# Scaling and multiplying the first experts of the second projection inside the last attention row, and gating in seven steps

**Trace summary.** One profiled execution on the slowest core, in us unless ns is written; L12 is line 12 of the kernel. 1 busy time (PEld: TensorE's weight loads), 2 busy tenths in 40 slices (PEclk: granted clock), 3 DMA queues, 4 the chain that ended last, 5 costly groups with the idle time before them and its releaser, 6 DMA issues.

```text
span 1187.5 us, 17667 instructions
## 1 busy us (share of the span) xinstructions
PE 1051.4 (89%) x6096; PEld 600.4 (51%) x6096; DVE 811.5 (68%) x2063; ACT 626.0 (53%) x1274; POOL 207.1 (17%) x302
## 2 busy tenths in 40 slices
PE   7889988789999989978999888898879899889996
PEld 3533322222223223336888665565556688666764
DVE  5788989889988888637666365756586666355442
ACT  2354566567788868852333355554433233255544
POOL 3221132510000000001000043323230000044323
PEclk9798999899999999989999899999989999899999
DMA  4000001100001000013333000010022333000000
GB/s 135 1 2 1 1 1 37 36 2 1 1 1 54 1 1 2 1 37 108 124 125 124 1 1 1 0 55 1 2 71 90 107 123 124 4 4 6 10 9 10
DMA packets 18233, 42.08 MB, mean 35 GB/s; under 512 B 3008, under 2 KB 7664, under 8 KB 18144
## 3 DMA queue, kind: packets, MB, share of 16 engines
q1 hardware_dynamic: 16160, 39.98, 9.9%
q10 hardware_dynamic: 1696, 0.56, 0.3%
q0 software_dynamic: 288, 0.41, 0.2%
HBM read 39.57 MB, written 1.31 MB: 34 GB/s over the span
## 4 chain that ended last, share of the span: by engine, by line
PE 63%; DVE 22%; ACT 8%; issue 4%; POOL 2%; DMA 0%; ACTq 0%; POOLq 0%; DVEq 0%
PE psum L1203 21%; PE psum L1072 10%; DVE m_part L1443 9%; PE psum L1281 6%; PE psum L1053 6%; PE psum L1024 4%; PE psum L1236 4%; PE psum L971 3%; PE psum L1271 3%; DVE fm L1664 2%; ACT o_sb L912 2%; ACT probs L787 2%; DVE xn L1358 1%; PE psum L1031 1%; PE psum L1020 1%
## 5 line engine op out<-in xcount | busy, mean ns | idle before, releaser
L1443 DVE TENSOR_REDUCE m_part<-psum 128x1 f32<-128x384 f32 (+4 forms) x620 | 346.2, 617 | 56.8 <-PE psum L1024 42.8
L787 ACT ACTIVATE probs<-psum 128x512 f32<-128x512 f32 x544 | 293.8, 601 | 135.5 <-PE psum L1053 107.2
L1024 PE MATMUL psum<-kT,after_q 56*128 56x128 bf16 (+3 forms) x832 | 188.5, 315 | 21.6 <-DVE m_part L1443 19.3
L1053 PE MATMUL psum<-after_q,kT 59*128 59x512 bf16 x544 | 169.7, 387 | 19.9 <-ACT probs L787 18.1
L888 ACT ACTIVATE xs_halves<-after_a 128x512 fp32r<-128x512 f32 x128 | 80.9, 632 | 151.2 <-DVE after_a L1558 85.6
L1072 PE MATMUL psum<-probs,v_ones 128*32 128x512 f32 x1088 | 147.3, 614 | 0.0
L1281 PE MATMUL psum<-w_expert_o,aoT 128*128 128x512 f32 x384 | 119.8, 426 | 23.4 <-ACT after_q L928 8.1
L1567 DVE TENSOR_TENSOR xs_halves<-after_a,xs_halves 128x512 fp32r<-128x512 f32 x128 | 89.1, 696 | 64.5 <-ACT xs_halves L888 64.5
L1203 PE MATMUL psum<-xs_halves,w_expert_q 128*128 128x512 f32 x384 | 114.4, 406 | 17.5 <-ACT xs_halves L888 17.5
L1053 PEld LDWEIGHTS psum<-after_q,kT 59*128 59x128 bf16 x544 | 41.7, 95 | 152.0 <-ACT probs L787 110.6
L685 POOL TENSOR_TENSOR qkv<-o_sb,v_ones 128x512 f32<-128x512 f32 x32 | 41.1, 1284 | 442.5 <-ACT v_ones L912 442.5
(11 more groups left out here) (219 smaller groups left out, 1238.7 us busy)
## 6 DMA issues: line engine op xcount, KB each, us to landing
rb<-rw_rows SPq DMA_DIRECT2D x43, 512.0 KB, 3.7
turn<-rw_rows SPq DMA_DIRECT2D x21, 512.0 KB, 3.7
X<-in_L_attn_a_x_dram SPq DMA_DIRECT2D x4, 256.0 KB, 6.3
out_dram<-X SPq DMA_DIRECT2D x4, 256.0 KB, 2.3
rw_rows<-rwT ACTq DMA_DIRECT2D x8, 32.0 KB, 1.6
sq_junk<-in_L_attn_b_W_U_dram POOLq DMA_DIRECT2D x1, 128.0 KB, 2.7
w_v<-in_L_attn_b_W_V_dram POOLq DMA_DIRECT2D x1, 128.0 KB, 6.0
w_qkv<-in_L_attn_a_Wq_dram ACTq DMA_DIRECT2D x1, 64.0 KB, 3.0
```

What stands on the lines that cost most here:

```text
L787: act.activation(probs[:, n % P_RING, :], st_bank(n), ACT.Exp, scale=SCALE_A).then_inc(probs_ready, 1)
L1024: last = pe.matmul(mx_bank(n)[:, w * a:w * a + w], qT[lo:lo + QK_ROWS, AT[i] % Q_RING, P * (j0 + a):P * (j0 + a) + P], kT[lo:lo + QK_ROWS, ...
L1053: last = pe.matmul(st_bank(n), kT[lo:lo + ST_ROWS, P * j:P * j + P], qT[lo:lo + ST_ROWS, AT[i] % Q_RING, w * x:w * x + w], start=True, sto ...
L1443: dve.tensor_reduce(m_part[:, j0:j0 + nj, r, piece], mx_bank(n)[:, 0:nj * nk * P].rearrange("p (a b) -> p a b", a=nj), AX_X, ALU.max).then ...
```

**Timings so far.**

| what | value |
|---|---|
| median of the timed runs | 1198.13 us |
| the profiled execution: its own time, its span | 1189.33 us, 1187.5 us |
| PE busy | 1051.4 us (89%) |
| DVE busy | 811.5 us (68%) |
| ACT busy | 626.0 us (53%) |
| POOL busy | 207.1 us (17%) |
| L1203, idle of PE before its matmuls | 17.5 us, most until ACT L888 |
| mean granted clock of TensorE | 0.966 |

**Reference program.**

```python
x = x + attn_a(layernorm(x))        # multi-query causal attention, 16 heads of 8, T = 2048, width 128
x = x + ffn(layernorm(x))           # mixture of 16 experts, the first time
x = x + attn_b(layernorm(x))        # gated linear scan over time
x = x + ffn(layernorm(x))           # the same mixture, the second time

def ffn(h):
    logits = l2norm(h) @ l2norm(sim, 0) - sigmoid(gates)
    gated  = relu(logits)
    mask   = (gated > 0), and the top 2 experts where no logit is positive
    rw     = softmax(where(mask, gated, -inf))                  # weight of each expert, per token
    q, k, v = (einsum('btc,ech,bte->bth', h, W, rw) for W in (q_proj, k_proj, v_proj))
    ao     = causal_softmax(q k^T / sqrt(128)) v                 # one head, width 128
    return einsum('bth,ehc,bte->btc', ao, o_proj, rw)
```

**Modification.** Three experts of group 0 of the second projection are scaled, split and multiplied in the last row of the first attention (tile 15 and the row after it). The second projection then begins with its fourth expert. The gating is done in seven steps in place of six: the DVE work on the logits is cut in two, and the places of all gatings change. Group 2 of layer 1 is now gated in the second quarter of the second projection and group 3 in the third quarter.

```diff
+EARLY = 3
-"gate": (1.3, 2.2, 0, 3.5, 2, 0),
+"gate": (1.3, 2.2, 0, 2, 1.5, 2, 0),
...
-        put("gate", (0, g), [("A", first + n) for n in (0, 6, 12, 18, 25, 32)])
+        put("gate", (0, g), [("A", first + n) for n in (0, 6, 12, 18, 21, 26, 32)])
-    put("gate", (0, 1), [("P", 0, 0, e) for e in (7, 8, 9, 11, 13, 15)])
+    put("gate", (0, 1), [("P", 0, 0, e) for e in (7, 8, 9, 10, 12, 13, 15)])
-            put("gate", (1, g - 2), at[2:14:2])
+            put("gate", (1, g - 2), [at[n] for n in (2, 4, 6, 8, 9, 11, 13)])
-    put("gate", (1, NG - 2), [("P", 1, 0, e) for e in (0, 3, 4, 7, 9, 11)])
-    put("gate", (1, NG - 1), [("P", 1, 1, e) for e in (1, 2, 4, 7, 9, 13)])
+    for g in (NG - 2, NG - 1):
+        put("gate", (1, g), [("P", 1, g - 1, e) for e in (0, 2, 4, 5, 7, 9, 11)])
...
# ACT, project
-                        k = xs_n(layer, g, e)
-                        act.wait_ge(xs_ready, k + 1)
...
+                        if (layer, n) != (1, 0) or e >= EARLY:
+                            scaled_high(xs_n(layer, g, e))
# ACT, expert_attention
+                        if (layer, i) == (0, NT - 1):
+                            for e in range(EARLY - 1):
+                                scaled_high(xs_n(1, GROUPS[1][0], e))
                         if i:
                             scale_outputs(stage, layer, i - 1, 3)
...
                 aoT_copy(stage, NT - 1)
+                if layer == 0:
+                    scaled_high(xs_n(1, GROUPS[1][0], EARLY - 1))
# PE, project
-                        if n or e >= LAG:
+                        if n or e >= (LAG + EARLY if layer else LAG):
                             project_expert(layer, *steps[E * n + e - LAG])
# PE, row
+                early = (layer, i) == (0, NT)
+                if early:
+                    project_expert(1, GROUPS[1][0], 0)
                 if i == NT:
                     turn_output(stage, layer, i - 1)
+                if early:
+                    project_expert(1, GROUPS[1][0], 1)
                 for kind, c in row_steps(i):
+                    if early and c == 2:
+                        project_expert(1, GROUPS[1][0], 2)
# DVE, the gating
-                after(dve.tensor_copy(top_nof[:, :, :], top_no[:, :, 0:2]))
+                dve.tensor_copy(top_nof[:, :, :], top_no[:, :, 0:2]).then_inc(top_ready, 1)
+
+            def gate_mask(layer, g):
+                eg = [P, GT, E]
+                dve.wait_ge(top_ready, nth(layer, g) + 1)
# DVE, project
+                        if (layer, n) == (1, 0) and e < EARLY:
+                            continue
                         scale_tile(layer, g, e)
-                        if n or e:
+                        if n or e > (EARLY if layer else 0):
                             scaled_low(k - 1)
# DVE, expert_attention
+                        early = (layer, i) == (0, NT - 1)
+                        if early:
+                            scale_tile(1, GROUPS[1][0], 0)
+                            scale_tile(1, GROUPS[1][0], 1)
                         if i:
                             sum_experts(stage, layer, i - 1, 2)
+                        if early:
+                            scaled_low(k)
+                            scaled_low(k + 1)
                         attend_f(layer, i)
+                        if early:
+                            scale_tile(1, GROUPS[1][0], 2)
...
                     sum_experts(stage, layer, NT - 1, c)
+                    if (layer, c) == (0, 0):
+                        scaled_low(xs_n(1, GROUPS[1][0], EARLY - 1))
```

More of the change, by code:

```diff
@@ L127 @@
 SLOTS = HB * NT * (NT + 1) // 2
-STEP_WORK = {"prep": (1.3, 1.2, 0, .6, 2.5, 0, 0, 0, 0, 0), "gate": (1.3, 2.2, 0, 3.5, 2, 0),
+STEP_WORK = {"prep": (1.3, 1.2, 0, .6, 2.5, 0, 0, 0, 0, 0), "gate": (1.3, 2.2, 0, 2, 1.5, 2, 0),
              "finish": (0, .4, 0, .5), "sim": (.2, .2, .5, 1)}
@@ L260, in of_step @@
             stage = FFN_STAGE[at[0]]
-            kind = {2: "xT", 3: "logit", 5: "rT"}.get(step)
+            kind = {2: "xT", 3: "logit", 6: "rT"}.get(step)
             return [(kind, stage, at[1])] if kind else []
@@ L516, in hybrid_block_kernel @@
         att_ready, attT_ready, wo_copied = sem("att_ready"), sem("attT_ready"), sem("wo_copied")
-        logit_copied, gate_arg, gate_exp, rw_ready, rwT_ready = (
-            sem(n) for n in ("logit_copied", "gate_arg", "gate_exp", "rw_ready", "rwT_ready"))
+        logit_copied, top_ready, gate_arg, gate_exp, rw_ready, rwT_ready = (
+            sem(n) for n in ("logit_copied", "top_ready", "gate_arg", "gate_exp", "rw_ready", "rwT_ready"))
         rw_stored, rb_loaded = sem("rw_stored"), [sem(f"rb_loaded{n}") for n in range(RB_RING)]
@@ L806, in gate @@
                     xT_copy(FFN_STAGE[layer], g)
-                elif step == 3:
+                elif step == 4:
                     act.wait_ge(gate_arg, n + 1)
                     act.activation(gexp[:, :, :], gtmp[:, :, :], ACT.Exp).then_inc(gate_exp, 1)
-                elif step == 5:
+                elif step == 6:
                     take("rT", FFN_STAGE[layer], g)
@@ L876, in copy_v, with scaled_high @@
                                ACT.Copy).then_inc(fv_ready, 1)
+            def scaled_high(k):
+                act.wait_ge(xs_ready, k + 1)
+                if k >= XS_HALVES_RING:
+                    act.wait_ge(xs_used, k - XS_HALVES_RING + 1)
+                act.activation(xs_halves[:, k % XS_HALVES_RING, HI, :], xs[:, k % XS_RING, :],
+                               ACT.Copy).then_inc(xs_hi_ready, 1)
             def project(stage, layer):
@@ L1586, in gate @@
                 elif step == 4:
+                    gate_mask(layer, g)
+                elif step == 5:
                     gate_softmax(layer, g)
@@ L1716, in expert_attention @@
                         beside("T", layer, i, 2)
+                        early = (layer, i) == (0, NT - 1)
+                        k = xs_n(1, GROUPS[1][0], 0)
+                        if early:
+                            scale_tile(1, GROUPS[1][0], 0)
+                            scale_tile(1, GROUPS[1][0], 1)
                         if i:
                             sum_experts(stage, layer, i - 1, 2)
+                        if early:
+                            scaled_low(k)
+                            scaled_low(k + 1)
                         attend_f(layer, i)
+                        if early:
+                            scale_tile(1, GROUPS[1][0], 2)
                         beside("T", layer, i, 3)
```

**Forecast.** PE was taken to bound the projection, losing time to holes behind DVE and half clock. Junction 1.8 less 2 us brings nothing, gatings 4.8 + 3.4 = 8.2 us, the rest zero: 1190 us, range 1183 to 1199.

**Outcome.** Slower: a run takes 0.51% more time than it did.

The changed kernel takes 1202.20 us (median; 1193.33 to 1209.81), the kernel before 1195.63 us (1189.42 to 1199.45). The ratio is 1.0051 with a 95% interval of 1.0031 to 1.0071: slower by 0.5%, where 1190 us (range 1183 to 1199) had been forecast.

The account below looks back on a forecast made before the run.

Parts of the forecast that it names:

- Attention A and the other gatings I put at zero: Gatings in attention A and everywhere outside the second projection: moving or cutting them was given no time, gain or loss.
- Holes in the projections from the DVE block on the logits: Holes of 1.96 and 2.83 us close once the block is cut and moved: 4.8 us plus 3.4 us slow clock, 8.2 us.
- The junction brings nothing: Last attention row into second projection: row ends 4.5 us later, fourth expert 1.8 us earlier, 2 us lost to half clock.
- The strongest way to the other side: Early experts delay the last row's sum by 6.1 us, moved gatings open new holes: 1202 us; over 0.5% slower given 0.12.

**Why the prediction was wrong.**

The main cause of the measured outcome is a part of the change that the prediction gave no time to: the new places of the gatings in the first attention. Steps of a gating came to stand in front of work that PE waits for. In ACT's program the exponential of the mask stands right in front of the large exponential of rows 10 and 14, and the copy of the transposed weights in front of that of row 11. Row 15 has no large exponential; there the gating's softmax stands in DVE's program in front of the low half of the outputs' input, and PE was idle for 2.67 us before the outputs, where the kernel before had 0.46 us. In each place PE waited and half clock followed. From DVE's maximum in row 10 to the fourth expert of the second projection the changed kernel takes 128.1 us and the kernel before 106.5 us, 21.6 us more; 2.7 us of that are the early experts. By the traces, attention A with its finer gatings gives back 5.6 us and the two projections with their moved gatings 1.8 us and 3.5 us, together about half of the 21.6 us. Timed alone, the moved gatings of the projections give back more than that (0.9890 of the time before). A loss of 0.5% is left.

**"Attention A and the other gatings I put at zero." This step failed, twice over.** The plan has 16 places in four rows of the attention, four to a row, numbered from 0. In the first attention, the kernel before with the gating cut in seven steps and nothing moved but the mask and its exponential, from place 8 to place 9, takes 1.0120 (1.0075 to 1.0164) of the time of the kernel before. The kernel with only the projections' gatings moved takes 0.9890 (0.9846 to 0.9934) of the kernel before, and 1.0029 (1.0001 to 1.0058) if softmax and transpose move from places 10 and 12 to 11 and 13 as well. By row, in us:

| part of the first attention | before | changed | mask moved alone | projections' gatings moved | the same, softmax and transpose moved |
|---|---|---|---|---|---|
| maximum in row 10 to row 11 | 12.8 | 18.1 | 18.6 | 12.8 | 12.1 |
| row 11 to row 12 | 14.4 | 18.2 | 14.4 | 14.4 | 18.0 |
| row 12 to row 13 | 13.2 | 13.2 | 13.2 | 13.2 | 13.2 |
| row 13 to row 14 | 21.1 | 22.8 | 22.7 | 20.3 | 22.7 |
| row 14 to the fourth expert | 45.0 | 55.8 | 50.9 | 44.0 | 52.7 |

The two costs do not add: over these rows they are 13.3 us (119.7 less 106.5) and 14.1 us (118.7 less 104.6), and together, in the changed kernel without early experts, 20.6 us (125.3 less 104.6). In row 13 no step was moved; what is longer there goes with the granted clock. The step that I left out was to read each engine's program for what stands behind a moved side step. Places 9 and 13 come just before the next row's exponential in ACT's program, and after the maximum and the sums in DVE's; place 11 comes just before the next row's `aoT` in DVE's. PE's row for the outputs of row 15, in the kernel before and in the changed one:

```profile
845.72 0.98 PE L1281 MATMUL psum<-w_expert_o,aoT 128*128 128x512 f32 x3 [0.46 <-DVE aoT L1691]
...
862.28 1.65 PE L1291 MATMUL psum<-w_expert_o,aoT 128*128 128x512 f32 x3 [2.67 <-DVE aoT L1717]
```

In the same sentence lies a gain. In attention A the gating's exponential stood in front of a large exponential in the kernel before, and the finer gating removed that. The kernel before, in its last rows:

```profile
507.43 0.23 DVE L1538 TENSOR_TENSOR gtmp<-gtmp,gcol 128x64 f32<-128x64 f32 x1
507.69 0.26 ACT L809 ACTIVATE gexp<-gtmp 128x64 f32<-128x64 f32 x1 [4.07 <-DVE gtmp L1538]
507.85 1.55 ACT L787 ACTIVATE probs<-psum 128x512 f32<-128x512 f32 x3
508.49 1.09 PE L1053 MATMUL psum<-after_q,kT 59*128 59x512 bf16 x2 [2.98 <-ACT probs L787]
```

The changed kernel at the same work:

```profile
510.40 0.23 DVE L1530 TENSOR_TENSOR logits<-psum,x_inv 128x64 f32<-128x64 f32 x1 [6.83 <-PE psum L1113]
...
510.72 1.57 ACT L788 ACTIVATE probs<-psum 128x512 f32<-128x512 f32 x3 [0.72 <-PE psum L1063]
511.82 0.42 PE L1063 MATMUL psum<-after_q,kT 59*128 59x512 bf16 x2
```

ACT's wait of 4.07 us and PE's hole of 2.98 us are gone, since the gating's exponential now comes three slots behind the logits. From the fourteenth to the fifteenth copy of row sums the kernels with the old plan of attention A all take 26.95 to 26.96 us, and those with the new one 23.45 to 23.48 us. From the fifth to the fifteenth it is 375.5 to 378.5 us against 369.4 to 370.2 us. This is read from traces; no kernel was timed that changes attention A alone.

**Holes in the projections from the DVE block on the logits, 8.2 us.** The prediction added up two holes of DVE's block, 4.8 us, and the half clock behind each, 3.4 us, and let both close. The mechanism was right, also for the half clock behind the first hole, which the row that it read does not show: the next three matmuls still took 0.93 us, but 2 us later the granted clock was 0.50. With the gatings of the projections moved and nothing else, the kernel took 0.9890 of the time before. In the second projection behind its fourth expert PE's waits for the halves fell from 6.5 us to 2.7 us and that part from 153.6 us to 148.0 us. The term is thus 5.6 us there, below the 8.2 us, and the step that was mis-sized is that both holes close: the moved gatings left two of 1.04 us and 1.03 us. By the timed kernels it is 8 to 18 us (the interval of the ratio on 1197 us). Of the difference, 1.8 us are shorter waits for the halves in the first projection (3.9 us where they were 5.7 us), and 4 us (1.8 and 2.2) lie between DVE's first and fourth maximum of the two expert attentions, whose programs are the same and where the half clock of the kernel before did not come; why not is open.

**The junction brings nothing: 1.8 us gained, 2 us lost to half clock.** The prediction let the three early experts make the last row 4.5 us longer, the fourth expert come 1.8 us earlier all the same, and half clock behind a hole of 8 us take that back. The structure held: the last row ended later, the hole was 8.18 us, and the fourth expert met half clock (granted 0.50 in its first 4 us). With the moved gatings, adding the early experts leaves the fourth expert where it was (43.9 us behind the maximum of row 14, against 44.0 us), so the gain of 1.8 us was not there, and half clock costs 1.7 us in the rest of the projection. The term was mis-sized: early experts cost 0.5% on top of the moved gatings (0.9942 against 0.9890, but the intervals overlap) and 0.6% in the changed kernel (1.0051 against 0.9993, intervals that do not overlap). About 2 us of that are in the second attention, whose program is the same: they lie between its first and fourth maximum (12.8 us in the changed kernel and 12.6 us with the moved gatings, 10.7 us in both when the early experts are left out) and go with the granted clock there. The kernel before has 12.9 us without early experts, so that they cause it is not shown.

**"The strongest way to the other side".** It had the early experts push the last row's sum by their full 6.1 us and the moved gatings open new holes, at 1202 us. The time is the measured one, and that is luck: the path did not say where the holes open, and the sum beside it put all gatings outside the second projection at zero. They opened in the first attention, and the early experts are the smaller part.

The Trainium skill, page PSUM — Partial Sum Buffer, section Engine vs sequencer instructions, calls the queues of ScalarE, VectorE and GpSimdE strict FIFO. The traces agree: in row 10 of the changed kernel the large exponential has its input at 771.51 us and starts at 774.62 us, right behind a 64-column exponential that waited for DVE.

**What to carry to other kernels.**

Before a side step is moved, read on every engine which instruction that PE waits for stands behind it, and what the side step itself waits for. A step of 0.26 us can hold such an instruction for as long as its own input takes. Cutting a block in two helps where both parts fall behind the critical instruction of each engine (attention A, the projections) and hurts where one part falls in front of it. Filling idle time of PE pays only if the wait behind it doesn't depend on what the filling delays.

**What the runs showed of the hardware.**

Half clock came behind holes that looked small: a hole of 2.13 us and soon after one of 1.38 us, and three matmuls of 512 columns took 1.63 us where they take 0.94 us otherwise. In all eight traces the stretch from DVE's maximum in row 12 to the one in row 13 takes 13.18 to 13.21 us. Other stretches with the same program differ by where the clock fell: the first five rows of attention A ended at 132.3 to 142.8 us, by a granted clock of 0.85 to 0.91 in the first 100 us and 0.93 to 1.00 in the next. That is half of why one pair of traces showed 17.1 us between kernels whose medians lie 6.6 us apart. The second attention took 154.8 to 154.9 us in four traces and 156.8 to 157.1 us in four, with the same program. The 2 us lie between its first and fourth maximum: in the kernel before, the granted clock was 0.75 and then 0.50 in the first 8 us; in the kernel with only the projections' gatings moved it was 1.00.
